# New hand-written step orders, new PSUM banks and one turn fewer in the loop of a two-part graph network on one core

## The chip, the cores and the metric

The kernel runs on one core of a Trainium2 chip. The metric is the device time of one execution in microseconds (us), with the median of several runs as the time of a kernel. The core has TensorE (PE in the profile, with its weight loads as PEld), VectorE (DVE), ScalarE (ACT), GpSimd (POOL) and SyncE (SP), which issues all of this kernel's transfers.

## The reference

Thirty-two graphs of 256 nodes with 384 features each pass through two blocks with a residual; the adjacency matrix of a graph is used by both.

```python
h = relu(layernorm(x));  x = x + L0(h, adj)      # two graph layers
h = relu(layernorm(x));  x = x + L1(h, adj)      # 12 heads of attention
# L0, for l in 0, 1:
#   u = (h·m_left^T on and above the diagonal, h·m_right^T below it) / sqrt(384)
#   a = exp(u)*adj;  a = a / (sum(a) + 1e-10)
#   h = relu(norm(a @ (h W_lin^T + b)) * ln_a + ln_b)
# L1: scores = q k^T / sqrt(384) + 2*adj;  rows that are all zero give 0
#   out = softmax(scores) @ v;  out @ Wo^T + bo
```

Here `m_left` and `m_right` are `h` times two weight matrices of the layer.

## The kernel before

**Precision.** Every product of 384-long rows is made of three fp32r products: each operand is split into a high part (ScalarE copies it, rounding, as `..._hi`) and a low part (VectorE or GpSimd subtracts, as `..._lo`), and high·high, high·low and low·high are added in one PSUM bank (function `product`, line 928). So most tiles of TensorE are followed by a ScalarE copy and a VectorE subtraction before the next product can use them.

**Steps.** The work on a graph is cut into steps, and each engine runs its part of a step in the function `run` of its block. For the graph layers (l = 0, 1): `T` transposes the rows, 6 transposes (line 964), `G` makes `g` (left and right half, 18 matmuls in a bank, three banks, c = 0 to 2), `H` makes `h_lin`, `U` the scores (masked on VectorE at lines 830 and 834), `E`, `EH`, `EL` and `HH`, `HL` the exponential and the splits, `X` the product of attention and `h_lin` (line 1006), `N` the norm that ends the layer. For the attention: `CLa`, `CLp`, `CNORM` the norm, `CT` its transposes (line 1013), `QK` queries and keys of four heads (c = 0 to 2), `stack` four transfers through which SyncE puts their parts one above the other, `V` the values, `S` the scores of a pair of heads (k = 0 to 11, line 1039), `A`, `EX`, `R`, `RS`, `SC` the softmax on VectorE and ScalarE, `P` four transposes of the probabilities (line 1049), copied to `prob_t` by ScalarE (line 705), `O` the product with the values (line 1061), `Y` the output projection. `LNXa`, `LNXp`, `LNXb` are the first norm. SyncE's steps are `ldx`, `ldan`, `ldat`, `ldac`, `ldres` (inputs, two forms of the adjacency matrix, residual), `W` (one of ten weight matrices, 576 KB, ping-ponged through three buffers; ScalarE and VectorE split it in their own `W` steps), `VEC` (eight vectors spread over all partitions, 128x3072 fp32) and `store`.

**Order.** Each engine has three tables: `..._FIRST` is run once, `..._ORDER` is the body of a loop on that engine (`Fori`), `..._LAST` is run once. An entry of `..._FIRST` is (graph, step), one of `..._ORDER` (how far the graph lies behind n, step), one of `..._LAST` (how far it lies behind 32, step). Below, P3(29) is step `P` with k = 3 of graph 29, X(1,0) is `X` of layer 1 and block 0. In one turn of the loop the work of up to four graphs is interleaved; the loop runs n = 4 to 31, 28 turns. Nothing but the tables sets the order in which an engine does its work. Semaphores carry the data dependences, and an engine that waits holds everything behind it in its table.

**Banks.** Each of TensorE's steps writes one of eight PSUM banks, which `BANK` gives for the step's name. `tenants()` works out which step had the bank before, and TensorE waits until that one has been read. In the kernel before, P4 and P5 share bank 1, and O0 and X(1,1) share bank 0.

**First matmuls.** The first `G` of graph 0 waits for the splits of both weight matrices:

```python
if c == 0:
    if first:
        pe.wait_ge(weight_lo, 3 * l + 2)
    pe.wait_ge(gnn_free[l].sem, gnn_free[l].at(g, tile_index("T", NB)))
```

**Stack.** The three `stack` steps of a graph share two buffers, so that `stack` 2 waits for the scores S0 to S3, and ScalarE's copy for QK1 waits for the transfers of `stack` 0, that for QK2 for those of `stack` 1.

Of the kernel before, what the change touches and what calls it, by code (L numbers as in the profile page):

```python
# [1110 lines left out]
```

## Time and profile before

| | |
|---|---|
| median of 3 runs | 1874.28 us (1873.05 to 1874.49) |
| profiled execution | 1874.49 us |
| its span, first to last instruction | 1872.8 us |
| busy: PE, DVE, ACT, POOL | 97 %, 86 %, 71 %, 30 % of the span |
| mean granted clock of TensorE | 0.985 |

The span is nearly the whole of the device time; 1.7 us lie around it. The clock is a share of full speed (2.4 GHz); in the profile it is one of two levels, 1.2 and 2.4 GHz, at any moment, and a stretch's figure is their mean.

### The profile page before, as it was taken

What the parts mean: (1) busy time and instruction counts of PE and PEld (TensorE: products, weight loads), DVE (VectorE), ACT (ScalarE), POOL (GpSimd) and SP (SyncE); (2) the same over time, 40 slices, a digit from 0 to 9 for tenths busy, and PEclk for the clock granted to TensorE, in tenths of its full rate; (3) what the DMA queues carried; (4) which work ended last, traced back from release to release, by engine and by line L of the source; (5) the groups of instructions that cost most, each with busy time, mean ns of one, the idle gap of its engine ahead of it and who ended that gap; (6) DMA issues with size and microseconds to landing.
All of it is one profiled execution on the core that took longest, in us unless ns stands there. A gap on an engine that the chain in (4) does not pass through costs nothing.

```text
span 1872.8 us, 47507 instructions
## 1 busy us (share of the span) xinstructions
PE 1811.7 (97%) x13824; PEld 1717.1 (92%) x13824; DVE 1612.5 (86%) x5290; ACT 1324.1 (71%) x3755; POOL 556.5 (30%) x841
## 2 busy tenths in 40 slices
PE   4999999999999999999999999999999999999976
PEld 4889999999999999999999999999999999999964
DVE  5778889998889998888898888999888999888865
ACT  3276777776777777777777777787677777776676
POOL 2322223332222332322332222333222233232210
PEclk8999999999999999999999999999999999999987
DMA  5247655547756556756555765555774655675543
GB/s 208 36 67 119 93 82 89 91 83 109 109 77 83 87 91 99 109 85 88 80 91 93 109 96 77 86 91 86 109 108 73 86 89 89 102 109 83 70 73 57
DMA packets 146003, 171.51 MB, mean 92 GB/s; under 512 B 9392, under 2 KB 132272, under 8 KB 145840
## 3 DMA queue, kind: packets, MB, share of 16 engines
q1 hardware_dynamic: 145968, 171.09, 58.0%
q8 instruction: 17, 0.28, 0.1%
q14 instruction: 18, 0.15, 0.0%
HBM read 57.80 MB, written 12.58 MB: 38 GB/s over the span
## 4 chain that ended last, share of the span: by engine, by line
PE 92%; DVE 3%; ACT 2%; DMA 1%; issue 1%; POOL 0%; SPq 0%; DVEq 0%; ACTq 0%
PE ps_bank L928 63%; PE ps_bank L1049 9%; PE ps_bank L1006 7%; PE ps_bank L1061 5%; PE ps_bank L1039 5%; PE ps_bank L964 2%; PE ps_bank L1013 1%; ACT prob L685 1%; DMA prob_t<-in_w 1%; ACT prob L694 0%; DVE neg_t L877 0%; DMA qk_stack<-qk_parts 0%; ACT prob_t L705 0%; DVE att L830 0%; POOL att L588 0%
## 5 line engine op out<-in xcount | busy, mean ns | idle before, releaser
L694 ACT ACTIVATE prob<-prob,row_scale 128x256 f32<-128x256 f32 x768 | 343.7, 503 | 153.0 <-DVE row_scale L898 152.9
L685 ACT ACTIVATE prob<-neg_t,neg_max 128x256 f32<-128x256 f32 x768 | 382.7, 502 | 68.2 <-PE ps_bank L1049 40.3
L877 DVE CUSTOM_DVE_ANT_0 neg_t<-ps_bank,adj_c 128x256 f32<-128x256 f32 x768 | 292.4, 418 | 80.3 <-PE ps_bank L1039 66.3
L705 ACT ACTIVATE prob_t<-ps_bank 128x512 f32<-128x512 f32 x384 | 224.9, 596 | 92.5 <-PE ps_bank L1049 84.0
L885 DVE TENSOR_REDUCE any_t<-neg_t 128x2 f32<-128x512 f32 x384 | 258.4, 674 | 0.1
L1049 PE MATMUL ps_bank<-ident,prob 128*128 128x128 f32 x1536 | 221.4, 277 | 13.1 <-ACT prob_t L705 4.7
L1049 PEld LDWEIGHTS ps_bank<-ident,prob 128*128 128x128 f32 x1536 | 182.5, 143 | 23.8 <-ACT prob_t L705 6.5
L645 ACT ACTIVATE g_hi<-ps_bank 128x512 fp32r<-128x512 f32 x192 | 114.1, 594 | 103.9 <-PE ps_bank L928 103.9
L581 POOL TENSOR_TENSOR acc<-x,vecs 128x384 f32<-128x384 f32 x64 | 63.7, 1017 | 395.5 <-DMA out<-acc 395.5
L928 PE MATMUL ps_bank<-hT_hi,w_hi_left 128*128 128x256 f32 x576 | 169.4, 294 | 10.9 <-DVE hT_lo L739 10.9
L598 POOL TENSOR_TENSOR h_lin_lo<-h_lin,h_lin_hi 128x384 fp32r<-128x384 f32 x128 | 121.3, 948 | 160.9 <-ACT h_lin_hi L658 160.9
L1039 PE MATMUL ps_bank<-qk_stack 128*128 128x256 f32 x768 | 159.8, 298 | 3.0 <-DVE v L858 1.3
L928 PE MATMUL ps_bank<-hT_hi,w_lo_left 128*128 128x256 f32 x576 | 162.6, 282 | 0.0
L928 PE MATMUL ps_bank<-hT_lo,w_hi_left 128*128 128x256 f32 x576 | 162.5, 282 | 0.0
L928 PE MATMUL ps_bank<-hT_lo,w_hi_right 128*128 128x256 f32 x576 | 161.8, 281 | 0.0
L928 PE MATMUL ps_bank<-hT_hi,w_hi_right 128*128 128x256 f32 x576 | 161.7, 281 | 0.0
L928 PE MATMUL ps_bank<-hT_hi,w_lo_right 128*128 128x256 f32 x576 | 161.6, 281 | 0.0
L685 ACT ACTIVATION_READ_ACCUMULATOR prob<-neg_t,neg_max 128x1 f32 x768 | 147.3, 192 | 0.0
L812 DVE TENSOR_TENSOR g_lo<-ps_bank,g_hi 128x512 fp32r<-128x512 f32 x192 | 131.1, 684 | 11.6 <-ACT g_hi L645 11.5
L604 POOL TENSOR_TENSOR std<-mean_var,power 128x1 f32<-128x1 f32 x128 | 70.3, 550 | 233.5 <-DVE mean_var L752 233.5
L928 PE MATMUL ps_bank<-g_hi,hT_hi 128*128 128x384 f32 x384 | 134.1, 349 | 1.3 <-DVE g_lo L812 1.3
L928 PE MATMUL ps_bank<-w_hi_lin,hT_hi 128*128 128x384 f32 x384 | 135.0, 352 | 0.0
(124 smaller groups left out, 5689.3 us busy)
## 6 DMA issues: line engine op xcount, KB each, us to landing
qk_stack<-qk_parts SPq DMA_DIRECT2D x384, 256.0 KB, 6.3
x_in<-in_x SPq DMA_DIRECT2D x32, 384.0 KB, 7.6
x<-in_x SPq DMA_DIRECT2D x32, 384.0 KB, 3.7
out<-acc SPq DMA_DIRECT2D x32, 384.0 KB, 6.0
adj_tr<-in_adj_t SPq DMA_DIRECT2D x32, 256.0 KB, 6.5
adj_n<-in_adj SPq DMA_DIRECT2D x32, 256.0 KB, 8.3
adj_c<-in_adj SPq DMA_DIRECT2D x32, 256.0 KB, 8.2
weight_room<-in_w SPq DMA_DIRECT2D x4, 576.0 KB, 4.0
```

Of the source, the lines that this page charges most:

```text
L598: pool.tensor_tensor(h_lin_lo[:, s, :], h_lin[:, s, :], h_lin_hi[:, s, 0:H].bitcast(F32), ALU.subtract)\
L645: act.activation(g_hi[:, c, :], banks[BANK[step]][:, :], ACT.Copy).then_inc(gnn_hi[l].sem, 1)
L685: ins = act.activation(prob[:, k % PROB_BUFS, i, :], neg_t[:, k % 2, i, :], ACT.Exp, bias=neg_max[:, col:col + 1], scale=-1.0, accum_out=r ...
L694: ins = act.activation(prob[:, k % PROB_BUFS, i, :], prob[:, k % PROB_BUFS, i, :], ACT.Copy, scale=row_scale[:, col:col + 1])
L705: act.activation(prob_t[:, :, 2 * pr:2 * pr + 2, qb * P:(qb + 1) * P], banks[BANK[step]][:, :].rearrange("p (a b m) -> p a b m", a=NB, b=2 ...
L812: dve.tensor_tensor(g_lo[:, c, :], banks[BANK[step]][:, :], g_hi[:, c, :].bitcast(F32), ALU.subtract).then_inc(gnn_free[l].sem, 1)
L877: ins = dve.tensor_tensor_reduce(neg_t[:, k % 2, i, :], banks[BANK[step]][:, i * NODES:(i + 1) * NODES], adj_c[:, qb, :], -2.0, BIG, ALU.a ...
L885: dve.tensor_reduce(any_t[:, 2 * k:2 * k + 2], neg_t[:, k % 2, :, :], AX.X, ALU.max, apply_absolute_value=True).then_inc(any_ready.sem, 1)
L928: ins = pe.matmul(dst, stationary(a, c), moving(b, c), start=i == 0, stop=i == len(terms) - 1)
L1006: ins = pe.matmul(tile[:, 0:cols], att_parts[a][:, j, col:col + P], lin_parts[b][:, j, 0:cols], start=i == 0, stop=i == len(terms) - 1)
L1039: ins = pe.matmul(tile[:, i * NODES:(i + 1) * NODES], qk_stack[:, c % 2, head, 0, col:col + P], qk_stack[:, c % 2, head, 1, :], start=True ...
L1049: ins = pe.transpose(tile[:, col:col + P], prob[:, k % PROB_BUFS, i, b * P:(b + 1) * P], ident[:, :])
```

## The change

All tables of the five engines and `BANK` are written anew. The loop's turn is rotated: TensorE's begins with X(1,0) of graph n - 2 where it began with P3 and S7 of graph n - 3 and G(0,0) of graph n - 1, and these now end the turn before. The loop runs n = 4 to 30, 27 turns, and one more turn's work stands in the `..._LAST` tables. The wait for the weights ahead of the first `G` of a layer is split in two, for the left matrix and for the right one. SyncE issues the first weight matrix ahead of the vectors and the adjacency matrix ahead of the second one. In the loop, `ldan` and `ldat` go to the end of SyncE's turn. No instruction on data is added or left out.

The diff, cut to its core (a table has up to 30 such lines):

```diff
 TENSOR_ORDER = (
-    (3, "P", 3), (3, "S", 7), (1, "G", 0, 0), (2, "X", 1, 0), (2, "X", 1, 1), (1, "G", 0, 1), (3, "P", 4),
...
-    (3, "P", 10), (1, "T", 1, 0), (3, "P", 11), (1, "T", 1, 1), (2, "V", 1), (3, "O", 2), (1, "G", 1, 0),
...
+    (2, "X", 1, 0), (2, "X", 1, 1), (1, "G", 0, 1), (3, "O", 0), (1, "G", 0, 2), (3, "P", 4), (1, "H", 0, 0),
...
+    (3, "O", 1), (1, "X", 0, 0), (3, "P", 9), (1, "X", 0, 1), (2, "V", 0), (3, "P", 10), (3, "P", 11), (2, "V", 1),
+    (3, "O", 2), (1, "T", 1, 0), (2, "QK", 2), (1, "T", 1, 1), (3, "Y", 0), (2, "S", 0), (3, "Y", 1), (2, "S", 1),
...
+    (2, "S", 6), (2, "P", 1), (2, "P", 2), (2, "P", 3), (2, "S", 7), (0, "G", 0, 0),
 )
 SYNC_ORDER = (
-    (0, "ldx"), (1, "ldat"), (2, "stack", 0), (2, "ldac"), (2, "stack", 1), (0, "ldan"), (3, "store"), (1, "ldres"),
-    (2, "stack", 2),
+    (0, "ldx"), (2, "stack", 0), (2, "ldac"), (2, "stack", 1), (3, "store"), (1, "ldres"), (2, "stack", 2),
+    (0, "ldan"), (0, "ldat"),
 )
 TENSOR_FIRST = (
...
-    (1, "T", 0, 1), (1, "G", 0, 0), (0, "X", 1, 0), (0, "X", 1, 1), (1, "G", 0, 1), (1, "G", 0, 2), (1, "H", 0, 0),
...
-    (1, "U", 1, 1), (2, "T", 0, 1), (0, "S", 6), (0, "P", 1), (0, "P", 2), (0, "S", 7), (1, "X", 1, 0),
-    (1, "X", 1, 1), (0, "P", 3), (2, "G", 0, 0), (2, "G", 0, 1), (0, "O", 0), (0, "P", 4), (2, "G", 0, 2),
...
+    (1, "T", 0, 1), (0, "X", 1, 0), (1, "G", 0, 0), (0, "X", 1, 1), (1, "G", 0, 1), (1, "G", 0, 2), (1, "H", 0, 0),
...
+    (2, "T", 0, 1), (0, "S", 5), (0, "P", 1), (0, "S", 6), (0, "S", 7), (0, "P", 2), (2, "G", 0, 0), (1, "X", 1, 0),
...
 TENSOR_LAST = (
...
-    (2, "O", 0), (2, "P", 4), (2, "S", 8), (2, "S", 9), (2, "P", 5), (1, "CT", 0), (2, "S", 10), (1, "CT", 1),
-    (1, "QK", 0), (2, "P", 6), (2, "S", 11), (1, "QK", 1), (2, "P", 7), (2, "P", 8), (2, "O", 1), (1, "V", 0),
-    (2, "P", 9), (2, "P", 10), (2, "P", 11), (1, "V", 1), (2, "O", 2), (1, "S", 0), (2, "Y", 0), (1, "S", 1),
...
+    (2, "P", 3), (1, "X", 1, 1), (2, "P", 4), (2, "O", 0), (2, "P", 5), (2, "S", 8), (2, "S", 9), (1, "CT", 0),
+    (1, "CT", 1), (2, "S", 10), (2, "P", 6), (1, "QK", 0), (2, "S", 11), (2, "P", 7), (1, "QK", 1), (1, "V", 0),
+    (2, "P", 8), (2, "O", 1), (2, "P", 9), (2, "P", 10), (1, "V", 1), (2, "P", 11), (1, "S", 0), (2, "O", 2),
...
 SCALAR_FIRST = (
-    (0, "W", 0), (0, "W", 1), (0, "T", 0, 0), (0, "T", 0, 1), (0, "W", 2), (0, "G", 0, 0), (0, "W", 3), (0, "W", 4),
-    (0, "G", 0, 1), (0, "W", 5), (0, "G", 0, 2), (0, "HH", 0, 0), (0, "W", 6), (0, "W", 7), (0, "E", 0, 0),
...
+    (0, "W", 0), (0, "W", 1), (0, "T", 0, 0), (0, "T", 0, 1), (0, "W", 2), (0, "G", 0, 0), (0, "G", 0, 1),
+    (0, "W", 3), (0, "G", 0, 2), (0, "W", 4), (0, "W", 5), (0, "HH", 0, 0), (0, "HH", 0, 1), (0, "E", 0, 0),
+    (0, "W", 6), (0, "EH", 0, 0), (0, "E", 0, 1), (0, "EH", 0, 1), (0, "W", 7), (0, "T", 1, 0), (0, "T", 1, 1),
...
 VECTOR_FIRST = (
-    (0, "LNXa"), (0, "LNXb"), (0, "W", 0), (0, "T", 0, 0), (0, "W", 1), (0, "T", 0, 1), (0, "W", 2), (0, "W", 3),
...
-    (0, "N", 0, 1), (0, "T", 1, 0), (0, "T", 1, 1), (0, "W", 8), (0, "G", 1, 0), (0, "G", 1, 1), (0, "W", 9),
-    (0, "G", 1, 2), (1, "LNXa"), (0, "H", 1, 0), (1, "LNXb"), (0, "H", 1, 1), (0, "U", 1, 0), (0, "U", 1, 1),
...
+    (0, "LNXa"), (0, "LNXb"), (0, "W", 0), (0, "T", 0, 0), (0, "T", 0, 1), (0, "W", 1), (0, "G", 0, 0), (0, "W", 2),
...
+    (0, "W", 5), (0, "U", 0, 1), (0, "W", 6), (1, "LNXa"), (0, "X", 0, 0), (0, "X", 0, 1), (0, "N", 0, 0),
+    (0, "N", 0, 1), (1, "LNXb"), (0, "T", 1, 0), (0, "T", 1, 1), (0, "W", 7), (0, "G", 1, 0), (0, "G", 1, 1),
...
 VECTOR_LAST = (
...
-    (2, "CNORM"), (1, "U", 0, 0), (3, "R", 7), (3, "A", 7), (3, "RS", 7), (3, "R", 8), (2, "CT", 0), (3, "S", 9),
-    (1, "U", 0, 1), (3, "A", 8), (2, "CT", 1), (3, "R", 9), (3, "A", 9), (3, "S", 10), (3, "S", 11), (3, "A", 10),
...
+    (3, "RS", 7), (3, "S", 8), (2, "CT", 0), (2, "CT", 1), (1, "U", 0, 1), (3, "A", 8), (3, "S", 9), (3, "R", 8),
...
 SYNC_FIRST = (
-    (0, "ldx"), (0, "VEC"), (0, "W", 0), (0, "ldres"), (0, "W", 1), (0, "W", 2), (0, "W", 3), (0, "ldat"),
...
+    (0, "ldx"), (0, "W", 0), (0, "VEC"), (0, "ldan"), (0, "W", 1), (0, "ldres"), (0, "W", 2), (0, "ldat"),
...
 BANK = {
-    ("G", 1, 2): 0, ("O", 0): 0, ("S", 1): 0, ("U", 1, 1): 0, ("V", 0): 0, ("X", 0, 0): 0, ("X", 1, 1): 0,
-    ("CT", 1): 1, ("P", 1): 1, ("P", 4): 1, ("P", 5): 1, ("QK", 1): 1, ("S", 5): 1, ("H", 0, 1): 2, ("O", 1): 2,
...
+    ("T", 1, 1): 0, ("CT", 1): 1, ("G", 1, 0): 1, ("P", 2): 1, ("P", 4): 1, ("QK", 1): 1, ("U", 1, 0): 1,
+    ("H", 0, 0): 2, ("P", 0): 2, ("P", 1): 2, ("S", 1): 2, ("U", 0, 1): 2, ("X", 0, 1): 2, ("X", 1, 1): 2,
+    ("Y", 0): 2, ("G", 1, 2): 3, ("P", 11): 3, ("P", 5): 3, ("P", 8): 3, ("S", 0): 3, ("S", 10): 3, ("S", 2): 3,
...
+    ("QK", 2): 6, ("T", 0, 0): 6, ("O", 0): 7, ("P", 9): 7, ("S", 7): 7, ("U", 1, 1): 7, ("V", 1): 7,
 }
-LOOP_BEGIN = 4
+LOOP_BEGIN, LOOP_END = 4, GRAPHS - 1
...
                 elif kind == "G":
                     _, l, c = step
                     if c == 0:
-                        if first:
-                            pe.wait_ge(weight_lo, 3 * l + 2)
                         pe.wait_ge(gnn_free[l].sem, gnn_free[l].at(g, tile_index("T", NB)))
                     for i, side in enumerate(("left", "right")):
+                        if first and c == 0:
+                            pe.wait_ge(weight_lo, 3 * l + 1 + i)
...
-            with pe.Fori(LOOP_BEGIN, GRAPHS) as n:
+            with pe.Fori(LOOP_BEGIN, LOOP_END) as n:
```

## Rows read from the trace of the kernel before

**Rows 1.** The page: busy time and count by engine; one costly group.
```profile
PE 1811.7 (97%) x13824; PEld 1717.1 (92%) x13824; DVE 1612.5 (86%) x5290; ACT 1324.1 (71%) x3755; POOL 556.5 (30%) x841
...
L705 ACT ACTIVATE prob_t<-ps_bank 128x512 f32<-128x512 f32 x384 | 224.9, 596 | 92.5 <-PE ps_bank L1049 84.0
```

**Rows 2.** Busy time by stretch: us, each engine's busy time, granted clock, DMA share.
```profile
0.00:16.65 16.65, 1.52 (x7) 1.18 (x7) 6.12 (x12) 5.42 (x6) 1.49 (x10) 1.00 0.85 305
...
173.60:1732.10 1558.50, 1558.50 (x12099) 1485.85 (x12097) 1396.10 (x4622) 1145.99 (x3279) 486.02 (x728) 1.00 0.60 92
1732.10:1788.40 56.30, 54.68 (x422) 51.77 (x420) 45.82 (x152) 40.56 (x118) 15.91 (x24) 1.00 0.50 75
1788.40:1805.60 17.20, 9.73 (x62) 7.09 (x63) 15.07 (x53) 11.66 (x35) 4.73 (x8) 0.84 0.48 55
1805.60:1847.40 41.80, 29.02 (x203) 24.89 (x204) 23.94 (x95) 29.26 (x87) 1.96 (x2) 0.90 0.69 92
```

**Rows 3.** The chain of waits inside the loop: start, duration, what, instructions.
```profile
304.63 2.12 PE ps_bank L928 x18
...
316.81 1.57 PE ps_bank L928 x9
...
327.66 4.15 PE ps_bank L928 x36
...
340.13 1.31 PE ps_bank L1049 x12
```

**Rows 4.** Timeline, first 17 us: start, duration, engine, instruction, idle time before it.
```profile
4.01 1.02 DVE L729 BATCH_NORM_STATS2 x_stats<-x_in 128x6 f32<-128x384 f32 x2 [4.01 <-DMA x_in<-in_x]
...
9.95 1.16 ACT L629 ACTIVATE w_hi_left<-weight_room 128x1152 fp32r<-128x1152 f32 x1 [7.88 <-DMA weight_room<-in_w]
...
12.64 1.16 ACT L629 ACTIVATE w_hi_right<-prob_t 128x1152 fp32r<-128x1152 f32 x1 [1.52 <-DMA prob_t<-in_w]
...
14.69 1.35 DVE L783 TENSOR_TENSOR w_lo_right<-prob_t,w_hi_right 128x1152 fp32r<-128x1152 f32 x1
...
16.65 0.55 PE L928 MATMUL ps_bank<-hT_hi,w_hi_left 128*128 128x256 f32 x1 [8.11 <-DVE hT_lo L739]
```

**Rows 5.** Timeline, 31 to 37 us.
```profile
31.96 1.11 POOL L588 TENSOR_TENSOR att<-att,adj_tr 128x256 f32<-128x256 f32 x1 [2.07 <-ACT att L649]
...
33.04 0.97 POOL L598 TENSOR_TENSOR h_lin_lo<-h_lin,h_lin_hi 128x384 fp32r<-128x384 f32 x1
...
33.97 1.83 POOL L588 TENSOR_TENSOR att<-att,adj_tr 128x256 f32<-128x256 f32 x1
...
36.39 0.66 PE L1006 MATMUL ps_bank<-h_lin_hi,att_hi 128*128 128x386 f32 x1 [4.60 <-ACT att_hi L654]
```

**Rows 6.** TensorE's waits, 60 to 175 us: total, times, longest.
```profile
PE ps_bank L1006 <- DVE neg_max L877: 2.1, 1, 2.1
PE ps_bank L928 <- DVE hT_lo L739: 1.5, 1, 1.5
```

**Rows 7.** TensorE's waits after the loop, from 1731 us.
```profile
PE ps_bank L1049 <- ACT prob_t L705: 4.7, 3, 2.5
PE ps_bank L928 <- DVE cT_lo L739: 3.5, 2, 1.9
...
PE ps_bank L1061 <- DVE z L754: 2.1, 1, 2.1
```

**Rows 8.** The chain of waits near graph 31's QK0.
```profile
1804.05 0.39 ACT cT_hi L665
...
1805.63 4.20 PE ps_bank L928 x18
```

**Rows 9.** VectorE's timeline just before it.
```profile
1801.83 0.87 DVE L803 TENSOR_SCALAR c_norm<-x,c_mv,c_rstd 128x384 f32<-128x384 f32 x2
```

**Rows 10.** SyncE's issues at the end.
```profile
1811.51 2.62 SPq L499 DMA_DIRECT2D qk_stack<-qk_parts  x4
...
1835.67 2.60 SPq L499 DMA_DIRECT2D qk_stack<-qk_parts  x4
```

More of the change, by code:

```diff
@@ L223 @@
     (0, "EL", 0, 1), (0, "X", 0, 0), (0, "X", 0, 1), (1, "LNXp"), (0, "HL", 1, 0), (0, "HL", 1, 1), (0, "E", 1, 0),
[3 rows of a table removed]
[3 rows of a table added]
     (1, "EL", 1, 0), (1, "EL", 1, 1), (1, "X", 1, 0), (1, "X", 1, 1), (1, "CLp"), (2, "MASK"), (2, "E", 0, 0),
[2 rows of a table removed]
[3 rows of a table added]
 )
 GPSIMD_LAST = (
[4 rows of a table removed]
[6 rows of a table added]
+    (1, "X", 1, 1), (1, "CLp"), (1, "ACC"),
 )
 SYNC_FIRST = (
-    (0, "ldx"), (0, "VEC"), (0, "W", 0), (0, "ldres"), (0, "W", 1), (0, "W", 2), (0, "W", 3), (0, "ldat"),
-    (0, "ldan"), (0, "W", 4), (0, "W", 5), (1, "ldx"), (0, "ldac"), (0, "W", 6), (0, "W", 7), (1, "ldan"),
-    (0, "W", 8), (0, "W", 9), (1, "ldat"), (2, "ldx"), (0, "stack", 0), (1, "ldres"), (0, "stack", 1), (2, "ldat"),
-    (0, "stack", 2), (2, "ldan"), (1, "stack", 0), (3, "ldan"), (1, "ldac"), (3, "ldx"), (1, "stack", 1),
-    (0, "store"), (2, "ldres"), (1, "stack", 2),
+    (0, "ldx"), (0, "W", 0), (0, "VEC"), (0, "ldan"), (0, "W", 1), (0, "ldres"), (0, "W", 2), (0, "ldat"),
+    (0, "W", 3), (1, "ldx"), (0, "W", 4), (0, "W", 5), (0, "W", 6), (0, "ldac"), (1, "ldan"), (0, "W", 7),
+    (0, "W", 8), (0, "W", 9), (2, "ldx"), (1, "ldat"), (0, "stack", 0), (0, "stack", 1), (0, "stack", 2),
+    (3, "ldx"), (1, "ldres"), (2, "ldat"), (2, "ldan"), (3, "ldan"), (1, "stack", 0), (1, "ldac"), (1, "stack", 1),
+    (0, "store"), (2, "ldres"), (1, "stack", 2), (3, "ldat"),
 )
 SYNC_LAST = (
-    (1, "ldat"), (2, "ldac"), (2, "stack", 0), (2, "stack", 1), (3, "store"), (1, "ldres"), (2, "stack", 2),
-    (1, "stack", 0), (1, "ldac"), (1, "stack", 1), (2, "store"), (1, "stack", 2), (1, "store"),
+    (1, "ldx"), (3, "stack", 0), (3, "ldac"), (3, "stack", 1), (4, "store"), (3, "stack", 2), (2, "ldres"),
+    (1, "ldat"), (1, "ldan"), (2, "stack", 0), (2, "ldac"), (2, "stack", 1), (3, "store"), (2, "stack", 2),
+    (1, "ldres"), (1, "stack", 0), (1, "ldac"), (1, "stack", 1), (1, "stack", 2), (2, "store"), (1, "store"),
 )
 BANK = {
[8 rows of a table removed]
[8 rows of a table added]
 }
-LOOP_BEGIN = 4
+LOOP_BEGIN, LOOP_END = 4, GRAPHS - 1
 def tenants():
@@ L269, in tenants @@
         last[bank] = g, tuple(step)
-    for n in range(LOOP_BEGIN, GRAPHS):
+    for n in range(LOOP_BEGIN, LOOP_END):
         before = []
@@ L531, in _ @@
                 run(g, tuple(step))
-            with sp.Fori(LOOP_BEGIN, GRAPHS) as n:
+            with sp.Fori(LOOP_BEGIN, LOOP_END) as n:
                 for behind, *step in SYNC_ORDER:
@@ L615, in _ @@
                 run(g, tuple(step))
-            with pool.Fori(LOOP_BEGIN, GRAPHS) as n:
+            with pool.Fori(LOOP_BEGIN, LOOP_END) as n:
                 for behind, *step in GPSIMD_ORDER:
@@ L718, in _ @@
                 run(g, tuple(step))
-            with act.Fori(LOOP_BEGIN, GRAPHS) as n:
+            with act.Fori(LOOP_BEGIN, LOOP_END) as n:
                 for behind, *step in SCALAR_ORDER:
@@ L915, in _ @@
                 run(g, tuple(step))
-            with dve.Fori(LOOP_BEGIN, GRAPHS) as n:
+            with dve.Fori(LOOP_BEGIN, LOOP_END) as n:
                 for behind, *step in VECTOR_ORDER:
```

328 rows, old and new, of tables (BANK, GPSIMD_FIRST, GPSIMD_LAST, GPSIMD_ORDER) are left out of this document.

## The prediction

> **What bounds the kernel now.** The page comes first: TensorE is busy for 1811.7 of 1872.8 us, VectorE for 86 %, ScalarE for 71 % [rows 1]. That share is an average, so the stretches are read next [rows 2]. From 173.60 to 1732.10 us, which is 28 turns of the loop, TensorE is busy for every one of the 1558.50 us at full clock: 55.66 us per turn. It waits for nothing there. So the loop is bound by the number of TensorE's instructions, and a new order gains there only if the same instructions take less time in another sequence. The rest, 1872.8 - 1558.5 = 314.3 us, is the first tables (173.6) and the last (140.7). These are where TensorE idles: it starts on products only at 16.65; after the loop it is busy for 54.68 of 56.30, then for 9.73 of 17.20, then for 29.02 of 41.80 us [rows 2]. The reader is to see two different limits: instructions in the loop, chains across engines at both ends.
>
> **The loop: 0 us.** The tables hold the same steps per turn; only neighbours change. One QK product takes 2.12 us, a G and a QK back to back 4.15, nine matmuls of V 1.57 [rows 3]: a product of eighteen is worth 2.05 to 2.12, by what precedes it. Nine such products stand in a turn. If one turns from the short to the long form, 27 turns lose 27 x 0.07 = 2.0; if two turn short, they gain 3.9. I take 0, since the new order has about as many G and QK behind transposes and scores as the old. Inputs that arrive earlier gain nothing where nothing waits. The loop's own turn is free too: twelve transposes, P1 and P2 of one turn and P3 of the next, ran in 1.31 us, 0.44 per four, across it [rows 3]; so neither one turn fewer nor the same work written out in the last tables has a price.
>
> The Trainium skill (page "Runtime: NRT & Kernel Launch", section "Instruction fetch mechanics") says that a taken branch whose target is outside the two pages at hand stalls for a fetch, so that fewer turns would gain. The trace disagrees for this loop, by the 1.31 us of these twelve. With a stall of, say, half a us per turn one turn fewer would give 1866 - 0.5, which this measurement can't tell from the forecast.
>
> **The head: -4.9 us, in four terms.**
>
> *First product, -1.7.* The input lands at 4.01, the first weight at 9.95, the second at 12.64 [rows 4]. Between the first two landings lay VEC and W0, 1536 + 576 KB in 5.94 us, which is 356 KB per us; between the last two 384 + 576 KB in 2.69, the same. In the new order 576 + 1536 + 256 + 576 KB lie between the input and W1, 8.27 us, so W1 lands at about 12.25, 0.39 earlier: the residual's 384 KB (256x384 fp32) went behind it, the adjacency's 256 KB (256x256) ahead. VectorE split W1 for 1.35 us at 14.69 [rows 4], between the low parts of the two T tiles; both T now stand ahead of it, and the left half needs W0 alone. So the first product starts at 16.65 - 1.35 - 0.39 = 14.9. The split of W1 then has the left half of G to hide under, half of 2.1 us, and may be late by 0.2. Bounds: -1.3 (W1 no earlier) to -1.75. Late next is the adjacency matrix for the masks, but ldan is now ahead.
>
> *Attention of layer 0, -0.4.* TensorE waits 4.60 us for X(0,0) at 36.39 [rows 5]. GpSimd's second product of the exponential with the adjacency took 1.83 us at 33.97 where the first took 1.11; it ran beside VectorE's split of a weight and behind a 0.97 split of h_lin [rows 5]. The new tables put E ahead of a weight on ScalarE, but a weight's split still stands on VectorE at that place. Bounds: 0, and -1.1 (the 0.72 and some 0.4 of waiting ahead of it).
>
> *T of graph 1 and X(1,0) of graph 0, -0.8.* TensorE waited 1.5 us for the low part of T(1) [rows 6] with X(1,0) standing behind. VectorE now does the first norm of graph 1 around the statistics of X(0,0), under TensorE's wait for it, and X(1,0) goes ahead of G(0,0) into that gap. X(1,0) may not be ready then, so I take half. Bounds: 0 and -1.5.
>
> *X(1,0) of graph 1, -2.0.* TensorE waited 2.1 us in front of it, with VectorE on scores (the row names neg_max) [rows 6]. In the new table G(0,0) of graph 2 goes first, 2.1 us of work whose input is ready. Bounds: 0 and -2.1.
>
> **The tail: -3.3 us, in three terms.**
>
> *QK0 of graph 30, -1.6.* TensorE waited twice on cT_lo, 3.5 us in all, the longer 1.9 for graph 31 [rows 7]: 1.6 for graph 30, the idle 56.30 - 54.68 = 1.6 of that stretch [rows 2]. VectorE did U(0,1) and A8 between CT0 and CT1; now both CT come first. Late next would be U(0,1)'s reader, which is ScalarE's E, and TensorE doesn't need X(0,0) until O1 and more are done. Bounds: 0 and -1.6.
>
> *Graph 31 up to QK0, -1.0.* O0 of graph 30 waited 2.1 us on a row that names z, since X(1,1) held its bank 0; P5 waited on the copy of P4 in bank 1, one of three such waits of 4.7 in all, the longest 2.5 [rows 7]. Both ties go: O0 has bank 7, P4 and P5 have 1 and 3. But QK0 of graph 31 also hangs on VectorE's norm, whose last part ran at 1801.83 for 0.87 [rows 9], while ScalarE's copy of CT started at 1804.05 [rows 8]. From 1802.7 to 1804.05 lie 1.35 us, in which two CT must still run (0.33 each). So 0.7 to be had there and some of it ahead: I take 1.0. Bounds: 0 and -1.7. QK0 itself ran for 4.20 us [rows 8], twice the 2.12 of the loop, in a stretch whose granted clock is 0.84 [rows 2], behind the idling; if the clock is full there another 2.1 go, else 0, and I take 0, since TensorE still idles just before.
>
> *The last 67 us, -0.7.* From 1811.51 to 1835.67 three sets of transfers put QK's parts together, 2.6 us of issue each [rows 10], and each waits for scores of the set before; TensorE is busy for only 29.02 of 41.80 us [rows 2]. The order here changes mostly in fillers (S0 ahead of O2 and Y0). I take 0.7 for S0 alone, with +1 and -2 as bounds.
>
> **Sum.** -4.9 - 3.3 = -8.2 against the profiled execution of 1874.5 (span 1872.8 and 1.7 around it), which lies 0.2 above the median. 1874.5 - 8.2 = **1866.3 us**, 8.0 below the median or 0.43 %. About 0.2 % (3.7 us) is what a measurement of this kernel can tell from no change, so faster means under 1870.5 and slower over 1878.
>
> **Rivals.**
>
> *The ends swallow it.* At an end the next wait takes over: if the chain to X(0,0) hangs on the weights' splits, the head's first gains end there, and if S0 of graph 31 hangs on its transfers, the tail's are spent at 1847. For it: a 4.60 wait right behind the first product's gain [rows 5], three serial sets of transfers [rows 10]. Against it: each of the terms is a wait of TensorE with work ready behind. Head -2.2, tail -1.0: 1871.3, anywhere from 1870.5 to 1876. Chance 0.18.
>
> *A new wait in every turn (slower).* O2 now follows P11 with only V1 between, 1.57 us [rows 3], where T(1,1) and V1 stood, 1.57 + 0.33. O2 needs ScalarE's copy of P11, 0.60 on average [rows 1], behind those of P9 and P10. With ScalarE idle, 1.57 - 0.60 = 0.97 remain for two hand-overs and what lies ahead. From 1.0 us behind, each further us costs 27 us. Slower than 1878 needs 11.7 / 27 = 0.43 us per turn, so ScalarE 1.4 us behind. For it: ScalarE's order has three copies in a row there. Against it: it is 71 % busy, the other tight links got longer. At 0.5 us per turn: 1866.3 + 13.5 = 1879.8. Chance 0.10.
>
> *All bounds.* Each term at its far end and the clock full at QK0: -6.45 - 7.4 - 3.9 = -17.75, 1856.75. Half of that beyond the forecast, 1861 or less, has 0.10.
>
> *It does nothing,* since the chains through both ends come out as long as before: 1874.5. For it only that the loop has nothing to give [rows 2]; against it the 1.35 us that VectorE's split takes out of the first product's chain. Chance 0.02.
>
> The forecast itself has 0.60, from 1862 to 1870.5.
>
> **Range and chances.** 1860 to 1873.5 leaves out the new wait (0.10), the smallest gains (0.06) and the largest (0.04). Faster takes the forecast, the far end and a little of the first rival at its edge: 0.72. The rest of the first and the idle change give same, 0.18; slower 0.10. The likeliest case's own range is 1862 to 1870.5.
>
> **What the changed profile would show.** The first product at 14.9; X(0,0) near 34.3; no wait for X(1,0) of graph 1; S0 of graph 0 about 3 us earlier (the first three terms of the head). The loop still without waits, 55.65 us per turn; a row of TensorE waiting on prob_t in front of O2 (line 1061) 27 times would be the second rival. After the loop one wait on cT_lo, not two, and none on z in front of O0. Wrong would be: the head's gains gone by S0 of graph 0, or graph 31's S0 as long after U(1,1) as before.

## The result and the profile after

The changed kernel takes 1882.57 us (1882.1 to 1884.65, 5 runs) where the kernel before took 1874.28: ratio 1.0049, 95 % interval 1.0035 to 1.0063. It is slower by 8.3 us, and 1866.3 was forecast. The profiled execution is the longest of the five (1884.65); its span is 1882.9 us, 10.2 above that of before.

Stretches of the changed kernel, in the order of those of [rows 2]: up to the first product, 27 turns of the loop from X(1,0) of graph 2 to that of graph 29, then X(1,0) of graphs 30 and 31, QK0 of graph 31 and S8 of graph 31. The columns are those of [rows 2]; there the third and fourth stretch begin 2.9 us ahead of X(1,0), so that the table below, and not these two lines, compares them.

```profile
0.00:16.31 16.31, 1.51 (x7) 1.18 (x7) 4.71 (x11) 4.58 (x6) 1.49 (x10) 1.00 0.89 319
175.68:1689.24 1513.56, 1513.56 (x11666) 1439.97 (x11665) 1366.78 (x4458) 1115.54 (x3160) 467.79 (x702) 1.00 0.60 91
1746.78:1802.53 55.75, 53.68 (x410) 50.12 (x409) 47.85 (x157) 39.04 (x113) 15.84 (x25) 1.00 0.57 83
1802.53:1817.45 14.92, 9.70 (x56) 8.23 (x57) 11.80 (x42) 8.52 (x23) 2.56 (x5) 0.74 0.28 41
1817.45:1857.91 40.46, 29.04 (x201) 23.70 (x201) 24.06 (x95) 30.83 (x92) 0.00 (x0) 0.84 0.71 95
```

The loop is again full: TensorE is busy for all of 1513.56 us. But 1513.56 / 27 is 56.06 per turn and not 55.65. Where the 10.2 us of the span lie is read from the starts of the same steps in the two traces:

| start of | before | after | later by |
|---|---|---|---|
| first product | 16.65 | 16.31 | -0.34 |
| X(0,0), graph 0 | 36.39 | 35.88 | -0.51 |
| G(0,1), graph 1 | 68.45 | 72.48 | +4.03 |
| S0, graph 0 | 96.39 | 99.12 | +2.73 |
| G(0,1), graph 2 | 122.33 | 121.09 | -1.24 |
| X(1,0), graph 2 | 176.66 | 175.68 | -0.98 |
| X(1,0), graph 29 (27 turns on) | 1679.29 | 1689.24 | +9.95 |
| X(1,0), graph 30 | 1734.95 | 1746.78 | +11.83 |
| QK0, graph 31 | 1805.63 | 1817.45 | +11.82 |
| Y1, graph 31 | 1866.71 | 1877.43 | +10.72 |
| end of the span | 1872.77 | 1882.93 | +10.16 |

So the head gains 1.0 where 4.9 were forecast, the 27 turns lose 10.9, the turn that is now written out loses 1.9, and the tail gains 1.7 where 3.3 were forecast. The loop's figure repeats from execution to execution, the head's does not. In the profiles of e1, e2 and e4 (below), which run the same work in the same order ahead of the loop, X(1,0) of graph 2 starts at 172.97, 174.84 and 174.59, and in that of e3, which has the tables of before, at 175.34 and not 176.66.

**Where a turn loses.** Adding up each step of a turn from its start to the next step's, before and after, three are longer without a new neighbour to explain it: S7 takes 0.457 where it took 0.320, G(0,0) behind it 2.213 for 2.101, and U(0,0) 1.68 behind a score, where a product of nine behind a score took 1.57. Others change with their neighbours by up to 0.18 either way (P8 0.35 to 0.53, QK2 2.04 to 2.21, G(1,0) 2.23 to 2.11); e10 will show that all this comes to 0.02 per turn once the three are mended. These are VectorE, GpSimd and TensorE around S7 and G(0,0) of one turn:

```profile
338.62 0.73 POOL L623 TENSOR_TENSOR att<-att,adj_tr 128x256 f32<-128x256 f32 x1 [0.94 <-ACT att L684]
338.77 0.56 DVE L865 TENSOR_TENSOR att<-ps_bank,mask 128x384 f32<-128x384 f32 x1
...
339.31 0.87 POOL L633 TENSOR_TENSOR h_lin_lo<-h_lin,h_lin_hi 128x384 fp32r<-128x384 f32 x1
339.36 0.97 DVE L869 TENSOR_TENSOR att<-att 128x128 f32<-128x128 f32 x1
...
340.25 1.01 DVE L774 SCALAR_TENSOR_TENSOR hT_lo<-ps_bank,hT_hi 128x384 fp32r<-128x384 f32 x2
...
340.86 0.48 PE L1074 MATMUL ps_bank<-qk_stack 128*128 128x256 f32 x2
...
341.32 0.39 PE L963 MATMUL ps_bank<-hT_hi,w_hi_left 128*128 128x256 f32 x1
```

VectorE's small add behind U(1,1) (128x128, both inputs in SBUF) takes 0.97 us and ends 0.15 behind GpSimd's split of h_lin, step HL(1,1). By groups of instructions, first the kernel before, then after:

```profile
L834 DVE TENSOR_TENSOR att<-att 128x128 f32<-128x128 f32 x128 | 38.3, 300 | 4.4
```

```profile
L869 DVE TENSOR_TENSOR att<-att 128x128 f32<-128x128 f32 x128 | 57.3, 448 | 4.4
```

The mean of 128 adds goes from 300 to 448 ns: 19.0 us more in all. In the turn shown one of its four adds is held for 0.68 us, and VectorE is late by that for the low parts of T(0,0) and T(0,1), for which G(0,0) waits. U(0,0), 14 us on, waits for the low part of G(0,2) from VectorE; whether the same delay is behind that, e1 will tell. In the chain of the same trace G(0,0) is the 2.35 (with the waiting in front), U(0,0) the 1.74, where 2.10 and 1.57 are usual:

```profile
341.10 0.24 PE ps_bank L1074 x2
341.34 2.35 PE ps_bank L963 x18
...
355.26 0.23 PE ps_bank L1074 x2
355.49 1.74 PE ps_bank L963 x9
```

None of it stands among TensorE's waits: the idling is 0.14 us, the rest is a first matmul of 0.39 for 0.28 us, and both count as busy.

### The profile page after: what moved, and what is told of

Its sections match the earlier page's. It is cut to its first block, busy times and chain, and to the rows that moved or that the text cites. A ratio compares the mean times of both kernels' runs of the same rounds, so it can differ in the third digit from the quotient of the medians.

```text
span 1882.9 us, 47292 instructions
## 1 busy us (share of the span) xinstructions
PE 1823.8 (97%) x13824; PEld 1725.2 (92%) x13824; DVE 1636.5 (87%) x5290; ACT 1336.0 (71%) x3755; POOL 556.0 (30%) x841
## 4 chain that ended last, share of the span: by engine, by line
PE 90%; DVE 3%; ACT 2%; issue 2%; DMA 2%; POOL 1%; SPq 0%; DVEq 0%; ACTq 0%; POOLq 0%
PE ps_bank L963 62%; PE ps_bank L1084 8%; PE ps_bank L1041 7%; PE ps_bank L1096 5%; PE ps_bank L1074 4%; PE ps_bank L999 2%; PE ps_bank L1048 1%; DVE neg_t L912 1%; ACT prob L720 1%; DMA prob_t<-in_w 1%; DMA x<-in_x 0%; DMA qk_stack<-qk_parts 0%; ACT prob L729 0%; DVE any_t L920 0%; DVE att L865 0%
## 5 line engine op out<-in xcount | busy, mean ns | idle before, releaser
L729 ACT ACTIVATE prob<-prob,row_scale 128x256 f32<-128x256 f32 x768 | 338.3, 502 | 43.7 <-DVE row_scale L933 40.5
L740 ACT ACTIVATE prob_t<-ps_bank 128x512 f32<-128x512 f32 x384 | 216.6, 587 | 30.5 <-PE ps_bank L1084 27.5
L680 ACT ACTIVATE g_hi<-ps_bank 128x512 fp32r<-128x512 f32 x192 | 109.9, 587 | 83.5 <-PE ps_bank L963 83.4
L623 POOL TENSOR_TENSOR att<-att,adj_tr 128x256 f32<-128x256 f32 x128 | 96.1, 751 | 141.7 <-ACT att L684 141.6
```

The costliest lines, as they stand in the source:

```text
L680: act.activation(g_hi[:, c, :], banks[BANK[step]][:, :], ACT.Copy).then_inc(gnn_hi[l].sem, 1)
L729: ins = act.activation(prob[:, k % PROB_BUFS, i, :], prob[:, k % PROB_BUFS, i, :], ACT.Copy, scale=row_scale[:, col:col + 1])
L740: act.activation(prob_t[:, :, 2 * pr:2 * pr + 2, qb * P:(qb + 1) * P], banks[BANK[step]][:, :].rearrange("p (a b m) -> p a b m", a=NB, b=2 ...
```

## The experiments

Theory A is the collision just read: VectorE's add and GpSimd's split don't run together, and the delay reaches TensorE at G(0,0) and, as I first thought, at U(0,0). Rival B: the loop's branch, which moved behind quick matmuls, costs the time at G(0,0). Rival C: the products' new neighbours make them longer. Rival D: the order on GpSimd counts for itself.

Each was timed in turn with the kernel before, whose median in the three sets was 1873.47, 1873.95 and 1873.95. "Turn" is the sum of the steps' medians in the loop of the profiled execution; where a step is long in some turns alone, the mean turn is longer.

| run | us | against before | turn |
|---|---|---|---|
| changed kernel | 1882.57 | 1.0049 [1.0035, 1.0063] | 56.07 |
| e1, late split | 1875.58 | 1.0014 [1.0005, 1.0023] | 55.77 |
| e2, early split | 1876.46 | 1.0012 [1.0003, 1.0021] | 55.81 |
| e3, collision put into the kernel before | 1886.78 | 1.0080 [1.0065, 1.0094] | 56.13 (was 55.65) |
| e4, turn begun earlier | 1882.16 | 1.0052 [1.0038, 1.0065] | 56.07 |
| e5, T ahead of W1 | 1879.49 | 1.0038 [1.0024, 1.0052] | 56.05 |
| e6, weights first | 1877.11 | 1.0019 [1.0009, 1.0028] | 56.08 |
| e8, e6 with e1 and G(0,2) early | 1871.78 | 0.9989 [0.9981, 0.9998] | 55.77 |
| e9, e6's head in the kernel before | 1870.61 | 0.9981 [0.9972, 0.9991] | 55.65 |
| e10, e8 with three small steps behind G(0,2) | 1868.16 | 0.9969 [0.9957, 0.9981] | 55.67 |
| e11, X(1,1) behind X(1,0) | 1882.77 | 1.0046 [1.0033, 1.0060] | 56.07 |
| e12, W6 and W9 moved | 1880.13 | 1.0032 [1.0019, 1.0045] | 56.06 |
| e13, all of it | 1865.63 | 0.9957 [0.9943, 0.9970] | 55.67 |

### e1, e2, e3: the split of h_lin and the add

e1 and e2 edit GPSIMD_ORDER of the changed kernel, e3 that of the kernel before:

```diff
-    (1, "HL", 1, 0), (1, "E", 1, 0), (1, "HL", 1, 1), (1, "E", 1, 1),
+    (1, "HL", 1, 0), (1, "E", 1, 0), (1, "E", 1, 1), (1, "HL", 1, 1),    e1
+    (1, "HL", 1, 0), (1, "HL", 1, 1), (1, "E", 1, 0), (1, "E", 1, 1),    e2
...
-    (1, "HL", 1, 0), (1, "HL", 1, 1), (1, "E", 1, 0),
+    (1, "HL", 1, 0), (1, "E", 1, 0), (1, "HL", 1, 1),    e3
```

> The changed kernel, with GpSimd's split HL(1,1) moved in the loop behind both E(1,0) and E(1,1); nothing else. Theory A (collision): in the changed kernel's turn VectorE's 128x128 add behind U(1,1) takes 0.97 us beside GpSimd's 0.87 us split of h_lin, where it took 0.29 before; VectorE is 0.68 late from there on, and TensorE stands still in front of G(0,0) (0.25 per turn) and U(0,0) (0.13). Then the add is back at 0.29, the turn falls from 56.07 to about 55.7, and 27 turns give back 27 x 0.38 = 10.3 us: 1872.3. Rival B (the turn's branch now lies behind quick matmuls and costs the 0.25 at G(0,0)): at most the 0.13 at U(0,0) goes, 27 x 0.13 = 3.5: 1879. Rival C (the products' neighbours make them longer): 1882.6, the turn unchanged at 56.07.

> The kernel before, with HL(1,1) and E(1,0) of GpSimd exchanged in the loop; nothing else. Theory A: the split then starts 0.8 us after T(0,0), as VectorE's add does in that kernel, and the same collision comes: hT_lo 0.68 later, where G(0,0) had 0.35 to spare; 0.33 of standing still and about 0.11 for the restart of the matmuls, 0.44 to 0.5 per turn, 28 turns: +12 to +14, 1886 to 1888. Rivals B and C: no change, 1874.3.

> The changed kernel, with HL(1,1) of GpSimd ahead of E(1,0) in the loop, the order that the kernel before had; nothing else. Theory A: what costs is that the split meets one of VectorE's two adds, wherever it stands. ScalarE's HH(1,1) ends 0.97 us ahead of T(0,0) in this kernel (2.2 us in the one before), so the split would now run from 0.8 ahead to 0.1 behind it, over the add of U(1,0) at 0.7 ahead: that add is held in place of the other, VectorE is still some 0.6 late, and little comes back: 1880 to 1883, turn 56.0 to 56.1. Rival D (the order of GpSimd itself is what counts, E(1,0) early is bad): as with the late split, 1875.6, turn 55.77.

e3 shows it from the other side: the kernel before, with two neighbours on GpSimd exchanged, loses 13.3 us by the medians (28 turns x 0.48 are 13.4; 12 to 14 were expected), and has the same two rows:

```profile
339.05 0.86 POOL L598 TENSOR_TENSOR h_lin_lo<-h_lin,h_lin_hi 128x384 fp32r<-128x384 f32 x1
339.09 0.96 DVE L834 TENSOR_TENSOR att<-att 128x128 f32<-128x128 f32 x1
```

Here the idling is a little longer, and TensorE's waits in the loop show it, 26 times:

```profile
PE ps_bank L928 <- DVE hT_lo L739: 5.4, 26, 0.2
```

e1 gives back 7.0 us, not 10.3: S7 falls to 0.321 and G(0,0) to 2.101, but U(0,0) stays at 1.67. From X(1,0) of graph 2 to that of graph 29 a turn takes 55.81 in the mean, 0.25 less than in the changed kernel, and 27 x 0.25 are 6.8. With the collision gone the low part of G(0,2) still ends only 0.06 ahead of U(0,0): that part of theory A falls, and U(0,0) has a cause of its own. The add takes 0.29 and the split runs on its own:

```profile
336.60 0.29 DVE L869 TENSOR_TENSOR att<-att 128x128 f32<-128x128 f32 x1
336.81 1.01 DVE L774 SCALAR_TENSOR_TENSOR hT_lo<-ps_bank,hT_hi 128x384 fp32r<-128x384 f32 x2
...
338.21 0.86 POOL L633 TENSOR_TENSOR h_lin_lo<-h_lin,h_lin_hi 128x384 fp32r<-128x384 f32 x1
```

e2 went as forecast in its mechanism and not in its time. The collision moved to the add of U(1,0), which was held to 0.86:

```profile
335.56 1.85 POOL L633 TENSOR_TENSOR h_lin_lo<-h_lin,h_lin_hi 128x384 fp32r<-128x384 f32 x2 [1.78 <-ACT h_lin_hi L693]
...
336.69 0.86 DVE L869 TENSOR_TENSOR att<-att 128x128 f32<-128x128 f32 x1
```

But VectorE has some idle time ahead of U(1,1), so that only 0.42 of the 0.57 arrived at T, and hT_lo ended 0.16 ahead of G(0,0), which was enough: G(0,0) takes 2.103. U(0,0) stays at 1.67 here too. The time is near rival D's; the row of the add tells the two apart. So the split's place counts by what it meets and by what VectorE has to spare behind it.

### e4: the turn's branch

TensorE's S7 and G(0,0) are moved from the end of the turn to the head of the next (and the first and last tables to match); the order of work is the same.

```diff
 TENSOR_ORDER
+    (3, "S", 7), (1, "G", 0, 0),
     (2, "X", 1, 0), (2, "X", 1, 1), (1, "G", 0, 1), (3, "O", 0),
...
-    (2, "S", 6), (2, "P", 1), (2, "P", 2), (2, "P", 3), (2, "S", 7), (0, "G", 0, 0),
+    (2, "S", 6), (2, "P", 1), (2, "P", 2), (2, "P", 3),
```

> The changed kernel, with TensorE's turn beginning two steps earlier (S7 and G(0,0) at its head, so that its branch lies between P3 and S7, behind transposes as before the change); the order of all work is the same. Theory A: no change, 1882.6, turn 56.07. Rival B: the 0.25 per turn at G(0,0) goes, 27 x 0.25 = 6.7: 1875.9. Rival C: no change.

1882.16 and a turn of 56.07: moving the branch changes nothing, and rival B falls. Nor does e1 leave room for it, where S7 and G(0,0) are back at their old lengths with the branch behind them as in the changed kernel.

### e8 and e10: what was left at U(0,0)

e8 takes e6 (below) and e1, and exchanges a step each on ScalarE and VectorE; e10 goes on from e8:

```diff
 SCALAR_ORDER
-    (3, "O", 0), (3, "EX", 7), (3, "P", 4), (1, "G", 0, 2), (3, "P", 5),    e8
+    (3, "O", 0), (1, "G", 0, 2), (3, "EX", 7), (3, "P", 4), (3, "P", 5),
 VECTOR_ORDER
-    (1, "G", 0, 0), (2, "CLa"), (3, "R", 7), (1, "G", 0, 1),    e8
+    (1, "G", 0, 0), (1, "G", 0, 1), (2, "CLa"), (3, "R", 7),
 VECTOR_ORDER, on top of that    e10
-    (2, "N", 1, 1), (3, "R", 6), (1, "G", 0, 0), (1, "G", 0, 1), (2, "CLa"), (3, "R", 7), (3, "RS", 6), (1, "G", 0, 2),
+    (2, "N", 1, 1), (1, "G", 0, 0), (1, "G", 0, 1), (2, "CLa"), (1, "G", 0, 2), (3, "R", 6), (3, "R", 7), (3, "RS", 6),
```

> The run with the weights first, the late split HL(1,1) (1875.6 by itself), and for the wait that was left in front of U(0,0): ScalarE's G(0,2) ahead of EX7, which waits for P4, and VectorE's G(0,1) ahead of CLa. Theory A: the turn falls from 55.77 to 55.66, all of the loop's loss is gone: 1882.6 - 11.2 from the loop and - 6 from the head = 1865.5. If the remaining 0.11 per turn is the products' neighbours (rival C), the turn stays at 55.77: 1868.5.

> The kernel of the run before it with late split, weights first and G(0,2) early on ScalarE (1871.8, turn 55.77), in which the low part of G(0,2) still ended only 0.06 ahead of U(0,0); here VectorE does R6, R7 and RS6 behind that low part and not ahead of it, some 0.24 us. Theory A: the last of the loop's loss is U(0,0)'s input coming so late that its weight load can't run ahead: U(0,0) falls from 1.684 to about 1.57, the turn to 55.66, 27 turns give 3: 1868.8. Rival C (U(0,0) is longer because of its neighbours, S8 and CT0): the turn stays at 55.77, 1871.8.

The turn of e8 stayed at 55.77, which is what rival C had said. But e8's edit of the order had not reached U(0,0) at all: VectorE is at work nearly without a gap from N to G(0,2), so that exchanging two steps ahead of it leaves its end where it was, 0.06 us ahead of U(0,0). With three small steps taken out it ends 0.21 ahead, and U(0,0) falls from 1.67 to 1.575, the turn by 0.10. Why the input is late can be read from VectorE's timelines: before the change it makes the low part of G(0,0) ahead of X(1,0), at 344.95 of the turn shown; in the new order it does so behind both N, at 351.86, and the 0.67 us that this takes push G(0,2)'s low part back. From X(1,1) to U(0,0) TensorE takes as long as before (10.77 us for 10.63), and the time to spare fell from 0.60 to 0.05. Moving G(0,0) alone was not tried. In the chain of e10 G(0,0) is 2.10 and U(0,0) 1.57:

```profile
332.84 2.10 PE ps_bank L963 x18
...
346.50 0.23 PE ps_bank L1074 x2
346.74 1.57 PE ps_bank L963 x9
```

Rival C is left with 55.67 - 55.65 = 0.02 per turn, in sum over all new neighbours.

### e5, e6, e9: the first product

```diff
 SCALAR_FIRST
-    (0, "W", 0), (0, "W", 1), (0, "T", 0, 0), (0, "T", 0, 1), (0, "W", 2),    e5, e6
+    (0, "W", 0), (0, "T", 0, 0), (0, "T", 0, 1), (0, "W", 1), (0, "W", 2),
 SYNC_FIRST
-    (0, "ldx"), (0, "W", 0), (0, "VEC"), (0, "ldan"), (0, "W", 1), (0, "ldres"), (0, "W", 2), (0, "ldat"), (0, "W", 3),    e6
+    (0, "ldx"), (0, "W", 0), (0, "W", 1), (0, "W", 2), (0, "ldan"), (0, "ldat"), (0, "W", 3), (0, "VEC"), (0, "ldres"),
```

> The changed kernel, with ScalarE's T(0,0) and T(0,1) of graph 0 ahead of its copy of W1; nothing else. In the changed kernel W1 landed at 13.61 and not at the forecast 12.25, and ScalarE held both T behind it. If the first product hangs on that order alone, the left half of G starts at about 10.2 instead of 16.31 and the right half at 16.2 (W1 13.61 + 1.16 + 1.35) instead of 18.3: X(0,0) 2 us earlier, 1880.5. If the chain to X(0,0) hangs on later weights instead, X(0,0) stays at 35.9: 1882.6.

> The changed kernel with T ahead of W1 on ScalarE (as in the run before that put T first, 1879.5) and SyncE's first issues in the order ldx, W0, W1, W2, ldan, ldat, W3, VEC, ldres; nothing else. If W1's landing (13.61) is what held the first product, W1 lands near 7.5, the right half of G follows the left at once, and X(0,0) goes from 33.55 to about 30, the total to about 1876. If the chain to X(0,0) hangs on VectorE's and ScalarE's splits of the weights instead, X(0,0) stays near 33.5 and the total near 1879.5.

> The kernel before with the same head: W0, W1, W2, both adjacency forms and W3 ahead of VEC and the residual, T ahead of W1 on ScalarE and VectorE, G's wait split as in the change, low parts of g ahead of the later weights. Its loop and tail are untouched. If TensorE's late start is worth what it shows, the first product goes from 16.65 to 9.8, X(0,0) from 36.39 to about 30: 1874.3 - 6 = 1868. If the weights' splits take over, 1871 to 1874.

The rows of the changed kernel that answer to [rows 4]:

```profile
5.45 1.16 ACT L664 ACTIVATE w_hi_left<-weight_room 128x1152 fp32r<-128x1152 f32 x1 [3.38 <-DMA weight_room<-in_w]
...
13.61 1.16 ACT L664 ACTIVATE w_hi_right<-prob_t 128x1152 fp32r<-128x1152 f32 x1 [7.00 <-DMA prob_t<-in_w]
14.68 0.85 ACT L675 ACTIVATE hT_hi<-ps_bank 128x384 fp32r<-128x384 f32 x2
...
16.31 0.55 PE L963 MATMUL ps_bank<-hT_hi,w_hi_left 128*128 128x256 f32 x1 [7.67 <-DVE hT_lo L774]
```

W0 landed at 5.45, near what 356 KB per us give (5.6), W1 at 13.61 and not 12.25, while ScalarE stood idle for 7.00 us with both T behind W1. e5 starts the first product at 9.78 and X(0,0) at 33.55, e6 X(0,0) at 31.50; the medians fall by 3.1 and 5.5. e9 gives the kernel before 3.3 us with X(0,0) at 33.30, half of what was expected of it.

### e11, e12: what ate the head's gain

e11 puts X(1,1) of graph 0 directly behind X(1,0) in TENSOR_FIRST; e12 moves VectorE's W6 behind T(1,1) and its W9 behind H(0,1) of graph 1 in VECTOR_FIRST.

```diff
 TENSOR_FIRST    e11
-    (0, "X", 1, 0), (1, "G", 0, 0), (0, "X", 1, 1), (1, "G", 0, 1),
+    (0, "X", 1, 0), (0, "X", 1, 1), (1, "G", 0, 0), (1, "G", 0, 1),
 VECTOR_FIRST    e12
-    (0, "U", 0, 1), (0, "W", 6), (1, "LNXa"),
+    (0, "U", 0, 1), (1, "LNXa"),
...
-    (0, "T", 1, 1), (0, "W", 7),
+    (0, "T", 1, 1), (0, "W", 6), (0, "W", 7),
...
-    (1, "T", 0, 1), (0, "W", 9), (0, "X", 1, 0),
+    (1, "T", 0, 1), (0, "X", 1, 0),
...
-    (0, "CNORM"), (1, "H", 0, 1), (0, "CT", 0),
+    (0, "CNORM"), (1, "H", 0, 1), (0, "W", 9), (0, "CT", 0),
```

> The changed kernel with X(1,1) of graph 0 directly behind X(1,0) in the first table, as in the kernel before; in the changed one G(0,0) of graph 1 stands between them. If that G is what ate the head's gain, X(1,1) comes at 66.9 instead of 70.7, VectorE's norm of graph 0 with it, CT0 of graph 0 3 us earlier (78 instead of 81.4) and S0 2 to 2.7 us earlier (96.5 instead of 99.1); by G(0,1) of graph 2 1.5 to 2 of it are left: 1880.8. If the norm hangs on something else: 1882.6.

> The changed kernel with two of VectorE's weight splits in the first table moved off GpSimd's work on the exponentials: W6 from behind U(0,1) to behind T(1,1), W9 from behind T(0,1) of graph 1 to ahead of CT0. Theory A holds for the weights' splits too: GpSimd's product for E(0,1) took 1.84 us beside VectorE's W6 (0.73 when alone) and the two EL of layer 1 2.52 beside W9 (1.4 to 1.5 alone). X(0,0) then comes 1.1 us earlier (34.8), X(1,0)'s wait of 1.0 on att_lo goes: 1880.5. If the collision costs only where the loop repeats it: 1882.6.

e11's median is that of the changed kernel. Its profiled execution has S0 at 96.52, but 2.0 of these 2.6 us lie ahead of X(1,0) already, in front of the edit; from X(1,0) to S0 it takes 34.37 against 34.97. So G's place between the two X is not what ate the gain. e12's median is 2.4 lower. In the changed kernel the two EL took 2.52 beside VectorE's split of W9, and TensorE waited twice:

```profile
63.52 2.52 POOL L628 TENSOR_TENSOR att_lo<-att,att_hi 128x256 fp32r<-128x256 f32 x2
...
63.64 1.81 DVE L818 TENSOR_TENSOR w_lo_o<-weight_room,w_hi_o 128x1152 fp32r<-128x1152 f32 x1
...
64.15 0.59 PE L1041 MATMUL ps_bank<-h_lin_hi,att_hi 128*128 128x386 f32 x2 [2.18 <-ACT att_hi L689]
...
66.09 1.01 PE L1041 MATMUL ps_bank<-h_lin_hi,att_lo 128*128 128x386 f32 x2 [1.00 <-POOL att_lo L628]
```

In e12 the same EL took 1.41, the wait of 1.00 is gone, and GpSimd's product for E(0,1), 1.84 in the changed kernel, took 0.72:

```profile
33.20 0.72 POOL L623 TENSOR_TENSOR att<-att,adj_tr 128x256 f32<-128x256 f32 x1
...
61.10 1.41 POOL L628 TENSOR_TENSOR att_lo<-att,att_hi 128x256 fp32r<-128x256 f32 x2
```

The collision is not all of it. G(0,0) of graph 1 and both X of graph 0, one piece of work up to G(0,1) of graph 1, look like this in the kernel before, the changed kernel, e1 and e12, in this order (in the first, G(0,0) goes first; in the others the stretch begins at X(1,0)):

```profile
64.13:68.45 4.32, 4.32 (x31) 4.32 (x31) 1.22 (x3) 1.44 (x3) 2.36 (x4) 1.00 0.39 100
64.15:72.48 8.33, 7.33 (x30) 7.01 (x31) 4.23 (x9) 0.60 (x1) 2.43 (x3) 0.59 0.19 61
62.62:68.19 5.57, 4.58 (x30) 4.26 (x31) 4.04 (x9) 0.60 (x1) 2.43 (x3) 1.00 0.26 88
61.73:67.58 5.85, 5.85 (x30) 5.83 (x31) 2.93 (x8) 0.60 (x1) 1.32 (x3) 0.71 0.24 75
```

Of the 4.0 us that are lost here, 2.8 go with TensorE's clock, which fell to its lower level (1.2 GHz) at 65.41, behind the wait of 2.18 and around that of 1.00, for 6.83 us: e1 has the same tables up to here and the same two waits, its clock stayed at 2.4 GHz, and it took 5.57. Of the nine profiles with W9 at this place, the clock fell in seven and not in e1 and e8. Why it fell in the one and not in the other no run shows, and e12's median is for the two effects together.

### e13: all of it

e10 with the edits of e11 and e12.

> All of it: late split, weights first, T first, G(0,2) early with R6, R7, RS6 behind it, X(1,1) behind X(1,0), W6 and W9 moved. Without overlap of the gains: 1868.8 - 1.5 - 1.5 = 1866, 8 us below the kernel before. If the head's gains end at one next wait: 1868.8.

1865.63, 0.43 % below the kernel before, and the fastest of all. That it lies within 1 us of the forecast for the change is chance, since it gets there by other means: its loop is that of before, its first product starts at 9.84 and its S0 of graph 0 at 90.91.

## Why the prediction was wrong, point by point

**The step that failed is "The loop: 0 us"**: in the runs 27 turns lost 10.9 us. It says that the loop is bound by TensorE's instructions and that earlier inputs gain nothing where nothing waits, and it prices new neighbours and the branch; that an input can come later has no term. The one rival that asked this answered that "the other tight links got longer", by the steps of TensorE that lie between a tile and its reader. Two links show what that missed.

*T(0,1) to G(0,0), 0.25 per turn.* TensorE's steps did get longer here, by S5, and without the collision the time to spare grows from 0.35 to 0.59 us (e1). But what the distance must hold had changed with it: VectorE's add came to meet GpSimd's split, and 0.68 of delay used it up. e3 and e1 show this from both sides.

*G(0,2) to U(0,0), 0.10 to 0.13 per turn.* Here VectorE's own order did it: with the low part of G(0,0) behind N, the 0.60 us to spare were gone, with or without the collision. e10 shows the cost by taking three steps out of VectorE's way (its median is 3.6 us below e8's).

The neighbours, which the step took at 0, are worth 0.02 per turn: that part was right.

The opposite rival had the right kind (a new wait in every turn, 27 us for each us) and the wrong place. O2 has 0.8 us to spare in the changed kernel. The wait sits in front of G(0,0) and U(0,0), and ScalarE has no part in it. Its threshold of 0.43 per turn was nearly reached, 0.41, and the ends, which gave less than 3 us and not 8, did the rest with the written-out turn.

The Trainium skill says why the two engines meet (page "SBUF — State Buffer", section "SBUF: two separate sides"): VectorE and GpSimd share a pair of SBUF ports as an exclusive lock; a VectorE operation with two SBUF inputs and a GpSimd operation that reads SBUF can't run together, and the later one fully blocks. The rows agree: the add ended 0.15 behind the split in the changed kernel and 0.14 in e2, and the masking at 338.77, which reads PSUM, took its usual 0.56 beside GpSimd's 0.73. This rule spoke against the change and I had not weighed it, though [rows 5] showed a product of 1.83 for 1.11 beside a weight's split.

**A row of full busy time is no proof that nothing waits.** [rows 2] was read that way. For the kernel before nothing speaks against it, with 0.35 us to spare at G(0,0) and 0.60 at U(0,0); the same row after, 1513.56 of 1513.56, holds 10.9 us of loss.

**Term by term.** *First product, -1.7:* the mechanism was right, the size off: -0.3. Between the landings of W0 and W1 lay 2368 KB in 8.16 us, 290 KB per us and not 356, and the two T waited behind W1 on ScalarE, which I had not counted. *Attention of layer 0, -0.4:* -0.2, since the weight's split on VectorE still met GpSimd's product (e12). *T and X(1,0) of graph 0, -0.8:* the opposite came. From X(0,0) of graph 0 to G(0,1) of graph 1, behind the same work, it took 36.60 us for 32.06, so 4.5 were lost. X(1,0) was not ready, as the term had feared: it waited 2.18 and 1.00 us, and the clock fell behind (2.8 us by e1). *X(1,0) of graph 1, -2.0:* this came in full, and more. From S0 of graph 0 to G(0,1) of graph 2 it took 21.97 for 25.94; the wait of 2.1 is gone, and so are 3.41 us at the lower clock level that followed it (granted clock 1.00 for 0.93). *QK0 of graph 30, -1.6:* the wait on cT_lo went, as forecast, and so did the tie of O0 to z. But from X(1,0) of graph 30 to that of graph 31 only 0.6 were gained (55.75 for 56.39): TensorE was busy for 53.68 us and not 53.14, and 0.3 went into a new wait on the probabilities. These are rows after the loop:

```profile
PE ps_bank L1048 <- DVE c_norm L838: 3.6, 1, 3.6
...
PE ps_bank L963 <- DVE hT_lo L774: 1.3, 1, 1.3
```

*Graph 31 up to QK0, -1.0:* in place of the old waits CT0 of graph 31 now waits 3.6 us for the norm, on which the term had said that QK0 also hangs: X(1,0) to QK0 of graph 31 took 14.92, not 14.29. Here too the clock decides the rest. e4, with the same order of work, waits 3.9 us there and is still faster, at a granted clock of 0.87 for 0.74:

```profile
1801.73:1815.55 13.82, 8.28 (x57) 6.70 (x57) 11.62 (x42) 8.41 (x23) 2.55 (x5) 0.87 0.30 44
```

*The last 67 us, -0.7:* from QK0 to S0 of graph 31 there was a gain of 3.0 (15.60 for 18.64), of which QK0 itself gave 0.9 (3.28 for 4.20, since the clock rose to its upper level 2.4 us into it). From S0 to Y1 1.9 went again (44.38 for 42.44, at a granted clock of 0.70 for 0.74; which of the two follows from the other was not tried), and behind Y1 0.6 were gained. *The written-out turn, 0:* it lost 1.9, of which the 1.3 above stand in front of G(0,0) of graph 31. The collision is in it too: there an add meets a product of GpSimd, takes 0.85 for 0.29, and holds up hT_lo.

```profile
1742.64 0.73 POOL L623 TENSOR_TENSOR att<-att,adj_tr 128x256 f32<-128x256 f32 x1
1742.66 0.85 DVE L869 TENSOR_TENSOR att<-att 128x128 f32<-128x128 f32 x1
```

Another 0.2 is a wait on cT_lo; what the last 0.4 is was not tried, and stays open.

Two small sums of the prediction are off and move nothing: 27 x 0.07 is 1.9, and of the 4.15 for G and QK back to back 4.15 - 2.12 = 2.03 are left for the second.
